# Two powers of GpSimd placed ahead of the last chunks of a part, in a graph layer on 8192 nodes

**Profiler page.** One profiled execution on the slowest core, in us unless ns is written; L12 is line 12 of the kernel. 1 busy time (PEld: TensorE's weight loads), 2 busy tenths in 40 slices (PEclk: granted clock), 3 DMA queues, 4 the chain that ended last, 5 costly groups with the idle time before them and its releaser, 6 DMA issues.

```text
span 688.7 us, 6376 instructions; the slowest of 8 cores (666.5 to 688.7 us)
## 1 busy us (share of the span) xinstructions
PE 520.3 (76%) x1272; PEld 260.1 (38%) x1272; DVE 344.5 (50%) x488; ACT 241.9 (35%) x370; POOL 392.3 (57%) x385
## 2 busy tenths in 40 slices
PE   0758649564435587866776785799879999999997
PEld 0423213222112233322332232344335546566886
DVE  3755554433543364444444644646445655654654
ACT  2434334222212243333232323341233334444550
POOL 2633633778999955357665676628887674100005
PEclk9988888887766699989878697899989999999999
DMA  7999999999999999999999999999999999999995
GB/s 292 423 423 424 425 423 425 421 421 421 420 419 418 425 403 425 424 421 418 425 423 422 423 381 423 388 416 418 423 419 424 418 415 396 405 421 421 425 415 213
DMA packets 41222, 282.09 MB, mean 410 GB/s; under 512 B 4576, under 2 KB 4704, under 8 KB 18912
## 3 DMA queue, kind: packets, MB, share of 16 engines
q1 hardware_dynamic: 38304, 276.45, 96.9%
q10 hardware_dynamic: 2880, 5.24, 2.0%
HBM read 279.58 MB, written 2.10 MB: 409 GB/s over the span
## 4 chain that ended last, share of the span: by engine, by line
DMA 56%; PE 27%; DVE 7%; POOL 5%; issue 3%; SPq 1%; ACT 1%; DVEq 0%; POOLq 0%; ACTq 0%
DMA row_sb<-rows 51%; PE acc L542 22%; DVE sums L676 6%; POOL at_sum L795 5%; DMA at<-turned 5%; PE acc L581 3%; PE acc L569 2%; DVE at L784 1%; ACT row_sb L612 0%; POOL dis L805 0%; SPq L495 0%; SPq L481 0%; SPq L456 0%; ACT hd_own L642 0%; ACT xs L618 0%
## 5 line engine op out<-in xcount | busy, mean ns | idle before, releaser
L542 PE MATMUL acc<-at,xs 128*128 128x512 f32 (+1 forms) x752 | 363.0, 643 | 147.1 <-ACT xs L618 147.1
L795 POOL TENSOR_TENSOR at_sum<-at_sum,at 128x512 f32<-128x512 f32 (+1 forms) x282 | 324.8, 1152 | 138.3 <-DMA at<-turned 107.0
L676 DVE TENSOR_REDUCE sums<-row_sb 128x1 f32<-128x1368 f32 (+1 forms) x135 | 212.5, 1574 | 282.7 <-DMA row_sb<-rows 282.5
L542 PEld LDWEIGHTS acc<-at,xs 128*128 128x128 f32 x752 | 160.0, 217 | 345.6 <-issue 342.9
L612 ACT ACTIVATE row_sb<-row_sb 128x1368 f32<-128x1368 f32 (+1 forms) x135 | 180.7, 1338 | 290.1 <-DMA row_sb<-rows 289.5
L542 PE MATMUL acc<-at,hd_own 128*128 128x512 f32 (+1 forms) x280 | 106.2, 531 | 0.0
L805 POOL TENSOR_TENSOR dis<-dis,mhalf 128x1 f32<-128x1 f32 x48 | 26.4, 551 | 107.4 <-DVE dis L681 107.4
L542 PEld LDWEIGHTS acc<-at,hd_own 128*128 128x128 f32 x280 | 53.1, 190 | 51.7 <-issue 49.8
L618 ACT ACTIVATE xs<-xs,dis 128x256 f32<-128x256 f32 x44 | 22.3, 508 | 106.6 <-POOL dis L805 106.6
L701 DVE TENSOR_SCALAR xs<-xs,mv,rstd 128x256 f32<-128x256 f32 x48 | 33.0, 695 | 1.1 <-POOL rstd L811 1.0
L811 POOL TENSOR_TENSOR rstd<-vare,mhalf 128x2 f32<-128x2 f32 x24 | 17.0, 708 | 22.4 <-DVE vare L696 21.3
(11 more groups left out here) (42 smaller groups left out, 129.9 us busy)
## 6 DMA issues: line engine op xcount, KB each, us to landing
row_sb<-rows SPq DMA_DIRECT2D x90, 1368.0 KB, 11.8
row_sb<-rows SPq DMA_DIRECT2D x45, 1360.0 KB, 12.4
at<-turned SPq DMA_DIRECT2D x64, 512.0 KB, 13.8
at<-turned SPq DMA_DIRECT2D x31, 1024.0 KB, 12.8
at<-rows SPq DMA_DIRECT2D x6, 1368.0 KB, 14.6
xs<-x_others ACTq DMA_DIRECT2D x20, 256.0 KB, 7.9
at<-rows SPq DMA_DIRECT2D x2, 1360.0 KB, 14.7
hd_own<-x_own SPq DMA_DIRECT2D x4, 512.0 KB, 12.9
```

Source lines behind the costliest of these rows:

```text
L542: last = pe.matmul(acc[h][a][:, at_column:at_column + T * CHUNKS[c][5]], scaled[:, h * T:(h + 1) * T], chunk_tile(c, j), start=(k == FIRST ...
L676: nc.vector.tensor_reduce(row_sum(q), row_piece(q), AX_X, ALU.add).then_inc(dve_summed, 1)
L795: nc.gpsimd.tensor_tensor(columns, columns, chunk_tile(c, j), ALU.add).then_inc(chunk_added, 1)
```

**Starting point.**

| | before |
|---|---|
| median of 3 runs | 690.26 us (688.49 to 690.32) |
| profiled execution | 690.12 us, span 688.7 us (core 7) |
| working cores | 686.8 to 688.7 us, granted clock 0.88 to 0.89 |
| TensorE matmul busy | 520.3 us, 76% |
| GpSimd busy | 392.3 us, 57% |
| VectorE busy | 344.5 us, 50% |
| DMA | 282.09 MB, mean 410 GB/s |
| chain that ended last | DMA 56%, PE 27%, DVE 7%, POOL 5% |
| granted clock, 495 to 500, 500 to 505, 505 to 510, 510 to 515 us | 1.00, 0.68, 0.64, 1.00 |

**Task.**

```python
h = jnp.maximum(_layernorm(x, axis=-1), 0.0)      # x: 8192 x 256
deg = adj.sum(axis=1)                             # adj: 8192 x 8192
dis = (deg + 1e-8) ** (-0.5)
a_norm = dis[:, None] * adj * dis[None, :]
out = x + (a_norm @ h) @ W.T + b                  # W: 256 x 256
```

**Modification.** The steps of `power` are taken from a list instead of `n + 1`. A tile whose step lies less than 0.15 behind the end of one of the two-tile parts gets a step 0.45 lower. With part ends at 32.9, 34.8, 36.9 and 38.6 these are tile 32 (33 becomes 32.55) and tile 36 (37 becomes 36.55). The other 46 stay.

```diff
+NEAR_PART_END, POWER_AHEAD = 0.15, 0.45
+POWER_STEP = [n + 1 - POWER_AHEAD * any(0 < n + 1 - PART_ENDS[e] < NEAR_PART_END for e, (_, count) in enumerate(PARTS)
+                                        if count < QUARTER_TILES) for n in range(OTHERS)]
 POOL_ORDER = sorted(
     [(CHUNKS[c][0], 0, "add", c) for c in range(len(CHUNKS))]
-    + [(n + 1, 1, "power", n) for n in range(OTHERS)]
+    + [(POWER_STEP[n], 1, "power", n) for n in range(OTHERS)]
```

**Predicted.** The prediction took TensorE to set the end. A later own tile, +3.3 us, and slow matmuls now behind it, +2.7 us, sum to +6.0 us, with nothing for tile 36: 696.0 us, range 691.0 to 699.0.

**Effect.** The edit cost 0.92% of the run time.

The changed kernel takes 696.31 us (median of 5 runs, 694.95 to 696.57) against 690.26 us before: 1.0092 times as long, 95% interval 1.0081 to 1.0103. In the profiled executions all four working cores are longer: 694.1 to 694.8 us, where they had 686.8 to 688.7.

The account below looks back on a forecast made before the run.

Parts of the forecast that it names:

- GpSimd's wait: GpSimd, at the moved power of tile 32: it waits 3.2 us for the degree, and everything behind moves 3.2 us later.
- The forecast term for the later own tile: TensorE, at part 2's own tile: it starts at about 516.0 us instead of 512.7, costing 3.3 us.
- The gap moves: TensorE: the 6.38 us gap before tile 32 disappears, and one of 12.5 us stands before the own tile.
- The slow restart: TensorE's slow matmuls after a gap now fall behind the own tile instead of ahead of it: another 2.7 us.
- No way back: After TensorE's last idle gap, the chain of waits stays on TensorE through 416 matmuls and the work with W.
- The second power: Tile 36's moved power delays GpSimd by a similar 3 us where TensorE is already behind, and costs nothing.
- The way to the other side: Own degrees aren't held up, gap and slow matmuls are gained, the last row tile stops TensorE: 686.0 us; faster 0.12.

**Why the prediction was right.**

The forecast was 696.0 us, and the kernel takes 696.31 us, 1.0092 times (1.0081 to 1.0103) the time before. The main cause of the 6.1 us is the moved power of tile 32, in two parts. GpSimd waits in its fixed order for a degree that isn't there yet, which alone cost 3.5 us. And TensorE's idle gap, with the slow matmuls that follow it, moves from in front of tile 32 to in front of own tile 8, the next in TensorE's order, which alone cost 2.4 us.

1. **GpSimd's wait, forecast as 3.2 us.** It measured 3.69 us on core 3 and 3.7 to 4.7 us over the four working cores. Everything behind it moved along. The power of part 2's own degrees was forecast at 514.3 us from core 7's 511.14 and came there at 513.80; on core 3 it moved from 510.36 to 514.34. That 514.34 lies so close to the forecast is in part chance, since the forecast was made from another core's times. The Trainium skill says in PSUM — Partial Sum Buffer, Engine vs sequencer instructions, that "ScalarE/VectorE/GpSimdE queues are strict FIFO". By that rule, GpSimd can't take the ready additions during the wait; the trace agrees, with its six additions starting only after the power, at 494.97. With the wait alone, and the power left where it was, the kernel took 693.84 us, 3.5 us more than before by the ratio (1.0051, interval 1.0035 to 1.0068). The forecast term for the later own tile was 3.3 us. In the changed kernel that tile started 2.6 us later on core 7, from which the term was worked out, and 4.0 us later in the mean of the four cores.
2. **The gap moves, forecast from 6.38 us before tile 32 to 12.5 us before the own tile.** It measured 12.84 us on core 3 and ends at 515.80 us, and none stands before tile 32 on that core. Nothing is gained from tile 32's earlier 16 matmuls, because the next in TensorE's order need the own degrees. One figure on the way was off: TensorE was forecast to start 1.3 us behind the end of the own degrees' power, and started 515.80 - (514.34 + 0.70) = 0.76 us behind it.
3. **The slow restart, forecast as 2.7 us.** On core 3 twenty-four matmuls of the own tiles took 11.82 us after, 8.83 us before; in the mean of the four working cores they took 2.6 us longer. Before, the restart fell on tile 32's matmuls (16 in 9.77 us instead of 7.03), which ran while TensorE would have had to wait for the own degrees anyway. With the power early but GpSimd hardly waiting (0.60 us), the kernel took 692.20 us, 2.4 us more by the ratio (1.0035, interval 1.0024 to 1.0047). The granted clock on core 3 shows the restart: 0.50, which is 1.2 GHz, from 510 to 520 us, at the end of the gap and behind it, then 0.82 from 520 to 525 and 1.00, which is 2.4 GHz, from 525 to 530. TensorE: Matmul & The Clock Gate of the Trainium skill, What's actually happening, has it that "the default state is throttled, and activity releases the throttle"; the clock in these stretches agrees.
4. **No way back.** From the own tile on, TensorE had no gap on core 3, before or after. The 3.99 us of later start and 2.99 us of slow matmuls make 6.98 us, and the products end 6.97 us later.
5. **The second power, forecast to cost nothing.** In this change that held: the kernel with both moved takes 1.0092 times, with the first alone 1.0080 times (1.0059 to 1.0102). But it is so only because TensorE is late by then (7 us on core 3). Moved alone, the second cost 3.8 us (693.95 us, 1.0055 times, 1.0037 to 1.0073), with a TensorE wait of 2.76 us for own tile 12. No change had been expected there. In the kernel before TensorE waits for nothing at that tile, but the power of its degrees ended only 567.65 - 565.80 = 1.85 us before TensorE came: a part of a kernel in which no wait is listed can still have hardly any slack.
6. **The way to the other side**, 686.0 us if the own degrees weren't held up, is refuted in its own terms. When they weren't held up, with the power early and nearly no wait, the time was 692.20 us. Removing the gap before tile 32 gives nothing by itself, since TensorE then meets the own degrees.

**What to carry to other kernels.**

Before moving a step forward in an in-order engine, compare when the engine gets there with when its input is ready: a place ahead of the input turns into a wait for all that stands behind. A gap removed in front of one tile is worth something only up to the next release in the consumer's order, so follow that order one step further. Where an engine's clock falls in a gap, also ask what the slow work after it hides behind: the slow restart cost nothing in front of a tile behind which TensorE had to wait anyway, and 2.4 us in front of tiles that were already released.

**What the runs showed of the hardware.**

- In the changed kernel VectorE stood 9.71 us on core 3 before the own degrees' first step (6.05 us on the same core before), since it waits in its own fixed order too. The row pieces behind it were summed late (the next sum began at 511.91 us instead of 507.92), and the transfers ran at 260 GB/s from 510 to 515 us, where the same core had 416 before; with GpSimd's wait alone they fell to 236 GB/s from 505 to 510 us, and with the power early but nearly no wait they stayed at 421 and 426. That the late sums kept buffers from being filled again is the likely link, and wasn't tried by itself. The slower transfers held up nothing that TensorE waited for: its wait for the own features is the last on this core, the last row tile was scaled by 676.62 + 0.51 = 677.13 us, and TensorE needed it for the last quarter of the late products, at 663.38 + 0.75 * 27.79 = 684.22 us.
- The length of the slow restart varied from core to core at the same gap: after gaps of 9.06 to 9.10 us 24 matmuls took 10.35 to 11.75 us, after gaps of 12.83 to 12.86 us 10.96 to 11.82 us, where 8.83 us is their time at full clock. After shorter gaps, with the second power alone moved, it came on two cores and not on the other two: 16 matmuls took 8.80 us after gaps of 3.19 and 2.76 us (granted clock 0.51 and 0.56 from 570 to 572.5 us), and 7.11 us after gaps of 2.62 and 2.37 us (granted clock 1.00 throughout).
